# Stacked operand rows six apart, and their copies on SyncE's queue around the first maxima of a batch

### What does this kernel compute?

```python
x = x + xattn(layernorm(x), ctx, ctx)     # 32 query heads of 16, 8 key groups
x = x + ffn(layernorm(x))                 # routed experts, 4 of 32 for each token
...
qh = (q @ Wq.T).reshape(N, S_, HEADS, HEAD_DIM).transpose(0, 2, 1, 3)
kh = (k @ Wk.T).reshape(N, S_, GROUPS, HEAD_DIM).transpose(0, 2, 1, 3)
vh = (v @ Wv.T).reshape(N, S_, GROUPS, HEAD_DIM).transpose(0, 2, 1, 3)
kh = jnp.repeat(kh, GROUP_HEADS, axis=1)
vh = jnp.repeat(vh, GROUP_HEADS, axis=1)
score = jnp.einsum('bhqd,bhkd->bhqk', qh, kh) / math.sqrt(HEAD_DIM)
attn = jax.nn.softmax(score, axis=-1)
out = jnp.einsum('bhqk,bhkd->bhqd', attn, vh)
return out.transpose(0, 2, 1, 3).reshape(N, S_, EMBED) @ Wfc.T + bfc
```

### What does the change do?

The six stacked copies of a part are placed in rows 0 to 95 with a step of six (row 6d + place) instead of in blocks of 16 neighbouring rows. `stack_q` and `stack_k` move from ScalarE's queue to SyncE's: q ahead of the batch's first set of maxima, k behind it (in batch 0 both behind it). TensorE's wait for Wfc and the bias moves from ahead of the first batch to the first `project_out`; three transposes and one projection part move behind the score matmuls or the values of their step; the last projections before the first batch are reordered around the first transposed maxima.

```diff
-ROWS_OF_Q = ((0, 16, 32), (48, 64), (80,))
-ROWS_OF_K = ((0, 48, 80), (16, 64), (32,))
+PLACES = 6
+ROWS_OF_Q = ((0, 1, 2), (3, 4), (5,))
+ROWS_OF_K = ((0, 3, 5), (1, 4), (2,))
...
             def stack_k0():
-                        dst = kst[0][at:at + DH, :, :].rearrange("p g t -> p (g t)")
+                        dst = kst[0][at:ROWS_QK:PLACES, :, :].rearrange("p g t -> p (g t)")
...
             def stack_q0(c):
-                        dst = qst[0][at:at + DH, c::C, :]
+                        dst = qst[0][at:ROWS_QK:PLACES, c::C, :]
...
+            def stack_q(b, n):
+
+                if n == 0 and b >= 2:
+                    sp.wait_ge(st_ready, (b - 1) * H)
+                sp.wait_ge((q_hi, q_mid, q_lo)[n], q_counts(b, 1) + 1)
+                for at in ROWS_OF_Q[n]:
+                    dst = qst[b % 2][at:ROWS_QK:PLACES, :, :].rearrange("p h t -> p (h t)")
+                    sp.dma_start(dst, q3[b % 2][:, n, :]).then_inc(q_stacked, DMA)
+
+            def stack_k(b, n):
+
+                sp.wait_ge((k_hi, k_mid, k_lo)[n], b + 1)
+                for at in ROWS_OF_K[n]:
+                    dst = kst[b % 2][at:ROWS_QK:PLACES, :, :].rearrange("p g t -> p (g t)")
+                    sp.dma_start(dst, k3[b % 2][:, n, :]).then_inc(k_stacked, DMA)
...
             for b in range(NB):
                 for j in range(0, J, CH):
+                    if j == 0 and 0 < b < NB - 1:
+                        for n in range(3):
+                            stack_q(b + 1, n)
                     if chunk_at(b, j) < NB * NC:
                         stack_max(chunk_at(b, j))
+                    if j == 0 and b == 0:
+                        for n in range(3):
+                            stack_q(1, n)
+                    if j == 0 and b < NB - 1:
+                        for n in range(3):
+                            stack_k(b + 1, n)
...
-                    if b == 0 and j in (1, 2, 3):
-                        stack_k(1, j - 1)
-                        stack_q(1, j - 1)
-                    if 0 < b < NB - 1 and j < 3:
-                        stack_q(b + 1, j)
-                    if 0 < b < NB - 1 and 3 <= j < 6:
-                        stack_k(b + 1, j - 3)
...
             def project_out(b, t, cs):
+                if b == 0 and t == 0 and 0 in cs:
+                    pe.wait_ge(w_loaded, 2 * DMA)
...
-                if j == 6 and b:
-                    pe.wait_ge(mt_empty, b * NC + 3)
-                    transpose_o(b - 1, 0)
...
-                if j == 10:
-                    pe.wait_ge(mt_empty, b * NC + 4)
-                    transpose_values(b, 1)
...
+            def late_items(b, j):
+
+                if j == 6 and b:
+                    pe.wait_ge(mt_empty, b * NC + 3)
+                    transpose_o(b - 1, 0)
+                if j == 10:
+                    pe.wait_ge(mt_empty, b * NC + 4)
+                    transpose_values(b, 1)
                 if j == 14:
...
                     transpose_values(b, 2)
+
+            def last_items(b, j):
+
                 if j == 14 and b:
...
                     project_out(b - 1, 1, (0,))
...
-                    pe.wait_ge(v_empty, 1)
-                    project_q(1, 0, range(C))
-            project_q(1, 0, range(C, 2 * C))
+            pe.wait_ge(v_empty, 1)
+            project_q(1, 0, range(C // 2))
+            pe.wait_ge(xt_empty, 2 * TT)
             transpose_max(0)
+            project_q(1, 0, range(C // 2, 2 * C))
             pe.wait_ge(kst_ready, 1)
-            pe.wait_ge(w_loaded, 2 * DMA)
...
                     side_items(b, j)
                     for b1, j1 in maxima_of(b, j):
                         scores_for_max(b1, j1)
+                    late_items(b, j)
                     if j == 0 and b:
                         values(b - 1, G - 1)
                     elif j and j % 2 == 0:
                         values(b, j // 2 - 1)
+                    last_items(b, j)
```

More of the change, by code:

```diff
@@ L263, in deviations @@
                 act.activation(root[:, ts], lnv[:, ts], ACT.Exp, scale=-0.5).then_inc(root_ready, 1)
[L265 to L279, removed]
             def x0_evac(t):
@@ L784, in side_items @@
                         transpose_max(chunk_at(b, j))
+                if j == 15 and b:
+                    project_out(b - 1, 1, (1, 2, 3))
+            def late_items(b, j):
[5 more added lines that the diff above has]
+                    transpose_values(b, 1)
                 if j == 14:
@@ L796, in side_items @@
                     project_out(b - 1, 1, (0,))
-                if j == 15 and b:
-                    project_out(b - 1, 1, (1, 2, 3))
             pe.wait_ge(ident_ready, 2)
```

### What does the profiler show before the change?

How to read it: one execution, slowest core, us unless ns; L and a number is a source line. 1 busy time by engine, 2 the same in 40 slices (tenths; PEclk the granted TensorE clock), 3 DMA queues, 4 the chain that set the end, 5 groups by cost and what they waited for, 6 DMA issues and landing times.

```text
span 1196.5 us, 19012 instructions
## 1 busy us (share of the span) xinstructions
PE 1048.2 (88%) x5518; PEld 670.9 (56%) x5520; DVE 420.0 (35%) x1039; ACT 348.5 (29%) x643; POOL 296.9 (25%) x387
## 2 busy tenths in 40 slices
PE   7677979797979788862699999999999999999995
PEld 6545646455555444541466666666666566666663
DVE  4466546474646472459211111111111111111110
ACT  2134434243444354213222222222222222222221
POOL 2101010110102000011134444334343443434332
PEclk9789989898989898885799999999999999999998
DMA  6445050505051400284175577676757567676443
GB/s 206 156 62 60 27 63 23 65 22 67 20 76 22 55 2 1 91 305 187 38 211 144 142 205 210 180 202 177 213 142 209 139 200 203 157 209 169 116 72 54
DMA packets 51449, 146.65 MB, mean 123 GB/s; under 512 B 9552, under 2 KB 18896, under 8 KB 47056
## 3 DMA queue, kind: packets, MB, share of 16 engines
q1 hardware_dynamic: 20096, 85.67, 20.1%
q0 software_dynamic: 17632, 42.74, 18.3%
q10 hardware_dynamic: 13680, 17.70, 10.1%
HBM read 100.73 MB, written 29.36 MB: 109 GB/s over the span
## 4 chain that ended last, share of the span: by engine, by line
PE 49%; DMA 1%; issue 1%; POOL 0%; ACT 0%; DVE 0%; POOLq 0%; ACTq 0%
PE y_ps L1407 17%; PE g_ps L1390 14%; PE u_ps L1390 14%; PE xt_ps L1383 3%; PE at_ps L1399 2%; DMA xg<-xd,gidx 1%; POOL out_x L1294 0%; ACT yb L1326 0%; POOL gidx L1277 0%; ACT xT L1315 0%; DVE aT L1348 0%; ACT sg L1319 0%; DVE a L1361 0%; DVE a L1362 0%; POOLq L1301 0%
## 5 line engine op out<-in xcount | busy, mean ns | idle before, releaser
L1407 PE MATMUL y_ps<-W,aT 128*128 x468 | 215.6, 597 | 1.1 <-DVE aT L1348 0.8
L467 DVE TENSOR_REDUCE mx<-s 128x2 f32<-128x512 f32 x256 | 163.4, 682 | 120.8 <-PE s L621 120.6
L338 ACT ACTIVATE pt<-stp 128x512 f32<-128x512 f32 x256 | 139.3, 597 | 224.0 <-PE stp L635 224.0
L1294 POOL DMA_INDIRECT out_x<-yb,yidx x78 | 125.3, 1607 | 297.0 <-DMA out_x<-yb,yidx 129.7
L1390 PE MATMUL g_ps<-W,xT 128*128 x624 | 183.3, 437 | 0.9 <-ACT xT L1315 0.9
L1390 PE MATMUL u_ps<-W,xT 128*128 x624 | 181.2, 433 | 0.0
L1390 PEld LDWEIGHTS u_ps<-W,xT 128*128 128x128 f32 x624 | 119.0, 191 | 49.9 <-issue 0.8
L1390 PEld LDWEIGHTS g_ps<-W,xT 128*128 128x128 f32 x624 | 113.5, 192 | 39.0 <-issue 2.5
L635 PE MATMUL stp<-qst,kst 98*128 98x256 bf16 x512 | 82.1, 285 | 55.1 <-DMA qst<-nm 48.3
L1361 DVE TENSOR_TENSOR a<-u_ps,sg 128x192 f32<-128x192 f32 x78 | 27.9, 358 | 291.3 <-ACT sg L1319 291.3
L1407 PEld LDWEIGHTS y_ps<-W,aT 128*128 128x128 f32 x468 | 83.5, 192 | 77.3 <-issue 77.3
(11 more groups left out here) (172 smaller groups left out, 960.4 us busy)
## 6 DMA issues: line engine op xcount, KB each, us to landing
W<-in_wts SPq DMA_DIRECT2D x32, 2048.0 KB, 8.1
qst<-q ACTq DMA_DIRECT2D x42, 256.0 KB, 8.0
ctxT<-in_ctx SPq DMA_DIRECT2D x8, 512.0 KB, 3.4
xd<-r_xn SPq DMA_DIRECT2D x16, 256.0 KB, 2.0
out_x<-xs SPq DMA_DIRECT2D x1, 4096.0 KB, 13.9
kst<-k ACTq DMA_DIRECT2D x42, 64.0 KB, 4.1
xs<-in_x ACTq DMA_DIRECT2D x1, 2560.0 KB, 11.6
qst<-nm SPq DMA_DIRECT2D x128, 2.0 KB
```

Source lines behind the costliest of these rows:

```text
L338: act.activation(pt[g % 2][:, 2 * (j % 2) + r, :, :], stp[n % STP][:, :, :], ACT.Exp, scale=DH ** -0.5).then_inc(exp_done, 1)
L467: dve.tensor_reduce(mx[j // CH % 2][:, h:2 * G:G], s1[r][:, :, :], AX.X, ALU.max)\
L1294: pool.indirect_dma_start(out[:, :], bass.IndirectOffsetOnAxis(yidx[p][:, :], 0), yb[p][:, :], None, compute_op=ALU.add).then_inc(y_added, ...
L1407: m = pe.matmul(y_ps[:, :], aT[p][:, c, :], W[:, bass.ds(buf, 1), GW + c * D:GW + (c + 1) * D].rearrange("p a d -> p (a d)"), start=(c == ...
```

### How fast was the old version?

| | |
|---|---|
| time, median of 3 runs | 1194.41 us (1192.06 to 1197.83) |
| the profiled execution | 1198.28 us, span 1196.5 us |
| TensorE matmul busy | 1048.2 us (88%) |
| VectorE, ScalarE, GpSimd busy | 420.0, 348.5, 296.9 us |
| copies `qst<-q` on ScalarE's queue | 42 of 256 KB, median 8.0 us from issue to landing |
| copies `kst<-k` on ScalarE's queue | 42 of 64 KB, median 4.1 us |
| copies `qst<-nm` (maxima) on SyncE's queue | 128 of 2 KB |

### What did the forecast say?

TensorE was taken to bound attention, working almost without a break except for waits for maxima. Waits 44.5 us, slow clock 12 and bias 3 made 59 us, less some 4 for short waits: 55 us, so 1139 us, range 1124 to 1172.

### Did it help?

The kernel now needs 5.2% less time.

The kernel after takes 1133.07 us (1128.75 to 1136.42, 4 runs) beside 1194.06 us for the kernel before: a ratio of 0.9484, 95% interval 0.9438 to 0.9529, or about 61 us less. The first matmul of the routing stage starts at 427.90 instead of 491.07 us, 63 us sooner (the two profiled executions are 62.6 us apart), so attention gained it all.

A forecast was written before the change was run, and what follows sets the result against it.

The forecast's parts named there:

- The cause: Attention's copies of q and k: sixteen neighbouring destination rows slow them, so maxima come late; rows six apart should spread them.
- The rate: Copies of q at the batch's start: 200 GB/s estimated, so 1.57 MB take 8 us, through when the maxima come.
- The waits for maxima: Second chunk's scores (j = 4) in attention: TensorE's 8 waits between 100 and 440 us go, 44.5 us.
- The slow clock behind each wait: Matmuls after the j = 4 wait: TensorE no longer slow, about 1.7 us for each of seven waits, 12 us.
- The bias: Output bias: its 6.8 us wait leaves the path, but first maxima travel beside the same load; 3 us counted.
- The short waits and TensorE's order: TensorE in attention: some 4 us of short waits remain; moving transposes behind the score matmuls counts as nothing.
- The way to a slower end: Copies of q no faster, sharing one queue: maxima 2 us later in seven batches, about 1209 us; slower by over 0.5%: 0.04.

### Why was the prediction right?

**The cause was the rows, and it was named.** The forecast was that the rows of maxima came late because the copies of q and k into 16 neighbouring rows held the DMA engines at a low rate, and that rows six apart would copy faster. With the rows alone changed the kernel took 1141.96 us instead of 1196.45, 54 of the 61 us; with all of the change but the rows it took 1182.25 us. The copies went from 124 to 128 GB/s to 224 to 238 GB/s, at one and the same DMA share of about 1.06.

**The rate.** Forecast was 200 GB/s and 8 us for the 1.57 MB of q. The DMA engines are busy from about 96 to 103 us in batch 1, 7 us, and the maxima, issued from 100.9 on, find the queue nearly free.

**The waits for maxima.** Forecast was that 44.5 us between 100 and 440 us go. From 100 to 332 us, in the batches that copy, none is left, and 1.9 us remain in the rest of the stage from 60 to 410 us.

**The slow clock behind each wait.** Forecast were 12 us, from six matmuls that take 2.75 us behind a wait and 1.46 us elsewhere. TensorE's busy time fell by 16.1 us over the whole kernel (1048.2 to 1032.1) with the same number of matmuls, 5518; the granted clock in the batches rose from 0.92 to 1.00. The term was some 4 us too small, if all of the fall is put down to it.

**The bias.** Forecast was that moving its wait of 6.8 us saves 3 us, as the first maxima travel beside the same load. The first scores start at 41.88 instead of 43.61 us, 1.7 us sooner, and wait 6.28 us for their maxima. So the wait stayed under another name, as forecast, and the term was at least 1.3 us too large: with TensorE's new program alone the first scores started at 43.02 us, 0.6 us sooner. That the load is what holds these maxima was not tested.

**The short waits and TensorE's order.** Forecast was that some 4 us of short waits remain and that moving transposes counts for nothing. TensorE's new program alone gave 1195.69 us beside 1196.45, no difference. But within it 5.7 us of waits for VectorE's `qres` vanished, which the forecast did not have, and waits for VectorE's maxima rose, in the changed kernel from 8.2 to 19.6 us. The rise comes with the new program: this wait is 18.3 us with the program alone, and 8.0 us with the rows alone. This is the step that was mis-sized, 11.4 us more in one wait and 5.7 less in another; together they take back some 6 us, and that this is close to the 4 that were allowed is luck. The sum then came to 55 us forecast and 61 measured.

**The way to a slower end.** It was that rows six apart copy no faster, that q on the same queue ahead of the maxima delays them by 2 us more, and that the time is about 1209 us (1194.41 and seven times 2 us make 1208). The rows did copy faster. With the old rows in the changed kernel, which is that case, the time was 1182.25 us and the wait 5.8 us, less than the 7.2 us of before: q is issued right at the end of the batch before (first issue at 100.63, 1.4 us ahead of the batch's first scores). Its 16 us for q came from 100 GB/s, read from a window of 18 us with idle edges; within the copies the kernel before moved 124 to 128 GB/s, and the changed kernel with the old rows 118 to 119, which makes 13 us. So even slow copies would not have made it slower, and the price of that rival was too high by 27 us.

**What the parts are worth.** The rows alone bring 54 us, queue, order and TensorE's program without them 14 us, all together 61 us. The parts remove the same wait, so they do not add. How the 14 us divide between queue, order and TensorE's program was not measured; the program alone gave nothing with the queue and the rows as before. With fast copies, the maxima ahead of q instead of behind it gave 1135.95 us beside 1133.07, within the intervals.

### What carries over to other kernels?

In this kernel the destination rows set how fast a copy within on-chip memory went. The sign was a DMA share near 1 with a low GB/s beside it (1.07 and 128), and the layout of the rows was worth more than queue and order (54 us beside 14). Where a small, urgent transfer waits behind a large one, first ask why the large one is slow. Here the waits that were moved in TensorE's program turned up under other names; only the sum over all rows tells whether anything was gained.

### What did the runs show of the hardware?

The same bytes of q landed at four rates. In copies of 16 rows it was 118 to 128 GB/s for neighbours and 224 to 238 GB/s for rows six apart; in copies of eight rows it was 57 to 64 GB/s for neighbours and 154 to 156 GB/s (windows of 8 us) for rows six apart. The SBUF page of the Trainium skill (SBUF — State Buffer, the section on the DMA port swizzle) says that four neighbouring partitions share one of 16 ports, that partitions 32 apart share it too, and that a port carries about 27 GB/s. An estimate by that page: 16 neighbours reach four ports, 109 GB/s; eight neighbours reach two, 54 GB/s. Rows six apart reach 13 or 14 ports, some 350 GB/s or more by their count, which the runs do not show; but the fullest of these ports holds two of the 16 rows, and if it sets the time, that makes 218 GB/s. The runs lie 3 to 18% above these three estimates (109, 54 and 218); windows at full load also print shares above 1, so they may read a little high. For the two halves of eight rows six apart, one after the other, the same working gives 109 and 218, or 145 GB/s together. That the ports are the mechanism was not measured by itself, and no run tried rows 32 apart within one copy; a count of the rows on the fullest port comes near all four rates.

The DMA share was 0.49 to 0.55 with copies of eight rows, and 1.05 to 1.09 with 16. The Trainium skill's page DMA: Bandwidth & Descriptors, in its section on why a DMA increments its semaphore by 16, has the number of engines divide the outer sizes of both sides, which gives eight engines for 64 rows into 8; the shares agree. So a share of one half was not room to spare: it stood at 61 GB/s beside a TensorE that waited 142.8 us in all for the maxima.
